# A graph and attention layer on one core: update-phase loads cut to 32 and 64 rows, tail and copies reordered, and node-phase work placed on other engines

## The diff under test

Node phase: the bias `b1` is no longer added by VectorE from a copy on 128 partitions; TensorE adds a product of one row (ones by the bias), and ScalarE copies the result out. The product of far key features moves from VectorE to GpSimd, which already does that of the queries. A tile of `x` is loaded one tile earlier. Update phase: a unit's loads are cut into DMAs whose first dimension is 32 or 64 rows, where some had a first dimension of 4 or 2 (`head_a`, `plain`, `tail`): 16 DMAs a unit where there were 6. They wait on three sets of semaphores instead of two; `head_a` is loaded once both products of its unit are made, the rest once the unit is attended, and each half of `head_b` can be used for itself. On ScalarE `root2(f)` and `scale_z(f)` stand ahead of the two `spread` copies, on VectorE `centre_z(f)` ahead of `head(t + 1, 0)`. Stores of the last, partly filled tile are cut in two (48 and 5 rows) in the node and the combine phase.

```diff
@@ line 108 @@
 
+def row_parts(r):
+
+    return [(0, P)] if r == P else [(0, EVEN), (EVEN, LAST)]
+
+
 def tile_rows(t):
@@ line 375 @@
                 def body(t, i, p, r, nr):
+                    pool.wait_ge(k_ready, t + 1)
+                    if known(t, 1):
+                        pool.wait_ge(q_far, t)
+                    nc.gpsimd.tensor_tensor(kv[p][0:r, :, FAR:FAR + HQ], kv[p][0:r, :, 0:HQ], kv[p][0:r, :, HQ:HD], ALU.mult).then_inc(far_ready, 1)
                     pool.wait_ge(q_scaled, t + 1)
+                    pool.wait_ge(far_ready, t + 1)
                     if known(t, 2):
@@ line 388 @@
                 sp.dma_start(wqkv[:, :, :], a["wqkvT"].rearrange("(c k) f -> k c f", c=2)).then_inc(weights_in, 16)
-                sp.dma_start(b1_all[:, :], rows(a["b1"], P, HID)).then_inc(weights_in, 16)
+                sp.dma_start(b1_row[:, :], rows(a["b1"], 1, HID)).then_inc(weights_in, 16)
                 sp.dma_start(bqk_all[:, :], rows(a["bqkv"], P, 2 * D)).then_inc(weights_in, 16)
@@ line 402 @@
                     sp.wait_ge(xn_ready, t + 1)
-                    ahead = t + 2 if not isinstance(t, int) or t + 2 < NT else None
-                    if ahead is not None:
-                        n = LAST if isinstance(t, int) and t == NT - 3 else P
-                        sp.dma_start(x_in[p][0:n, :], x_d[bass.ds(ahead * P, n), :]).then_inc(x_loaded[p], 16)
+                    if isinstance(t, int) and t == 0:
+                        sp.dma_start(x_in[0][:, :], x_d[2 * P:3 * P, :]).then_inc(x_loaded[0], 16)
                     sp.dma_start(d["xn"][bass.ds(t * P, r), :], xn[p][0:r, :]).then_inc(xn_stored[p], 16)
+                    if known_before(t, NT - 3):
+                        n = LAST if isinstance(t, int) and t == NT - 4 else P
+                        sp.wait_ge(xn_ready, t + 2)
+                        sp.dma_start(x_in[1 - p][0:n, :], x_d[bass.ds((t + 3) * P, n), :]).then_inc(x_loaded[1 - p], 16)
                     sp.wait_ge(xT_ready, t + 1)
@@ line 411 @@
                     sp.wait_ge(p_ready, t + 1)
-                    sp.dma_start(d["proj"][bass.ds(t * P, r), :], proj[p][0:r, :]).then_inc(p_stored[p], 16)
+                    for r0, r1 in row_parts(r):
+                        sp.dma_start(d["proj"][bass.ds(t * P + r0, r1 - r0), :], proj[p][r0:r1, :]).then_inc(p_stored[p], 16)
                     if known(t, 1):
@@ line 418 @@
                 for p in range(2):
-                    for stored in (xn_stored, xT_stored, p_stored):
+                    for stored in (xn_stored, xT_stored):
                         sp.wait_ge(stored[p], 16 * ((NT + 1 - p) // 2))
+                    sp.wait_ge(p_stored[p], 16 * ((NT + 1 - p) // 2 + 1 - p))
                     sp.wait_ge(qT_stored[p], 32 * ((NT + 1 - p) // 2))
@@ line 474 @@
                                             bqk_all[0:r, :].rearrange("n (h e) -> n h e", h=2 * H), ALU.add).then_inc(raw_ready, 1)
-                    dve.wait_ge(p_done, t + 1)
-                    if known(t, 2):
-                        dve.wait_ge(p_stored[p], 16 * i)
-                    nc.vector.tensor_tensor(proj[p][0:r, :], ps_p[0:r, :], b1_all[0:r, :], ALU.add).then_inc(p_ready, 1)
                     if more:
@@ line 495 @@
                     dve.wait_ge(k_ready, t + 1)
-                    nc.vector.tensor_tensor(kv[p][0:r, :, FAR:FAR + HQ], kv[p][0:r, :, 0:HQ], kv[p][0:r, :, HQ:HD], ALU.mult).then_inc(far_ready, 1)
                     dve.wait_ge(k_copied, t + 1)
                     products(nc, kv[p], feat[p], r).then_inc(feat_ready, 1)
-                    dve.wait_ge(far_ready, t + 1)
                     dve.wait_ge(feat_ready, t + 1)
@@ line 563 @@
 
+                def copy_proj(t, i, p, r):
+                    act.wait_ge(p_done, t + 1)
+                    if known(t, 2):
+                        act.wait_ge(p_stored[p], 16 * i)
+                    nc.scalar.activation(proj[p][0:r, :], ps_p[0:r, :], ACT.Copy).then_inc(p_ready, 1)
+
                 def copy_qT(t, n, i, p, r):
@@ line 585 @@
                     nc.scalar.activation(norm[0:r, :], ssq[0:r, :], ACT.Sqrt, scale=SCALE * SCALE).then_inc(norm_ready, 1)
+                    copy_proj(t, i, p, r)
                     act.wait_ge(k_ready, t + 1)
@@ line 681 @@
                     for k in range(2):
-                        last = nc.tensor.matmul(ps_p[0:r, :], xT[p][:, k, 0:r], w1a[:, k, :], start=(k == 0), stop=(k == 1))
-                    last.then_inc(p_done, 1)
+                        nc.tensor.matmul(ps_p[0:r, :], xT[p][:, k, 0:r], w1a[:, k, :], start=(k == 0), stop=False)
+                    nc.tensor.matmul(ps_p[0:r, :], c["ones"][0:1, 0:r], b1_row[:, :], start=False, stop=True).then_inc(p_done, 1)
                     if nr:
@@ line 1077 @@
         xT_in = [l.sem(f"xT_in{p}") for p in range(2)]
-        head_in = [l.sem(f"head_in{p}") for p in range(2)]
+        a_in = [l.sem(f"a_in{p}") for p in range(2)]
+        b_in = [[l.sem(f"b_in{p}{k}") for k in range(2)] for p in range(2)]
         tail_in = [l.sem(f"tail_in{p}") for p in range(2)]
@@ line 1139 @@
 
-                def load_unit(g):
+                def lanes_of(g):
+                    return [(0, PER * WIDE)] if g < NU else [(h, LAST) for h in range(PER)]
+
+                def load_a(g):
 
-                    p, w, j = g % 2, width_of(g), g % 2 * 2
-                    row = BLOCKS * H * WIDE
-                    for lanes in ([range(PER)] if w == WIDE else [[h] for h in range(PER)]):
-                        h, n = lanes[0], len(lanes) * w
-                        for half in range(2):
-                            to = head_b[p][half * HD:(half + 1) * HD, :, :, :].rearrange("f b h n -> f b (h n)")[:, :, h * WIDE:h * WIDE + n]
-                            sp.dma_start(to, bass.AP(tensor=qT_d.tensor, offset=features(LINES - 1, j, h, g), ap=[[row, HD], [LINES * row, FB], [1, n]])).then_inc(head_in[p], 16)
-                        to = head_a[p][:, :, :].rearrange("f h n -> f (h n)")[:, h * WIDE:h * WIDE + n]
-                        sp.dma_start(to, bass.AP(tensor=qT_d.tensor, offset=features(0, j, h, g), ap=[[row, LINES], [row, HD], [1, n]])).then_inc(head_in[p], 16)
-                    sp.dma_start(plain[p][:, 0:w], bass.AP(tensor=qT_d.tensor, offset=features(0, j, 0, g), ap=[[WIDE, PER], [row, HD], [1, w]])).then_inc(tail_in[p], 16)
+                    p, row, j = g % 2, BLOCKS * H * WIDE, g % 2 * 2
+                    for h, n in lanes_of(g):
+                        for line in range(LINES):
+                            to = head_a[p][line * HD:(line + 1) * HD, :, :].rearrange("f h n -> f (h n)")[:, h * WIDE:h * WIDE + n]
+                            sp.dma_start(to, bass.AP(tensor=qT_d.tensor, offset=features(line, j, h, g), ap=[[row, HD], [1, n]])).then_inc(a_in[p], 16)
+
+                def load_b(g):
+
+                    p, row, j = g % 2, BLOCKS * H * WIDE, g % 2 * 2
                     for k in range(2):
-                        sp.dma_start(tail[p][:, k, 0:w], bass.AP(tensor=qT_d.tensor, offset=features(0, j + k, 0, g), ap=[[WIDE, 2], [row, TW], [1, w]])).then_inc(tail_in[p], 16)
+                        for h, n in lanes_of(g):
+                            for half in range(2):
+                                to = head_b[p][half * HD:(half + 1) * HD, 2 * k:2 * k + 2, :, :].rearrange("f b h n -> f b (h n)")[:, :, h * WIDE:h * WIDE + n]
+                                sp.dma_start(to, bass.AP(tensor=qT_d.tensor, offset=features(LINES - 1 + 2 * k * LINES, j, h, g),
+                                                         ap=[[row, HD], [LINES * row, 2], [1, n]])).then_inc(b_in[p][k], 16)
+
+                def load_tail(g):
+
+                    p, w, row, j = g % 2, width_of(g), BLOCKS * H * WIDE, g % 2 * 2
+                    for h in range(PER):
+                        at = features(0, j, h, g)
+                        sp.dma_start(plain[p][h * HD:(h + 1) * HD, 0:w], bass.AP(tensor=qT_d.tensor, offset=at, ap=[[row, HD], [1, w]])).then_inc(tail_in[p], 16)
+                        k, half = h // 2, h % 2 * TW
+                        sp.dma_start(tail[p][half:half + TW, k, 0:w], bass.AP(tensor=qT_d.tensor, offset=at, ap=[[row, TW], [1, w]])).then_inc(tail_in[p], 16)
 
@@ line 1157 @@
                 load_xT(0)
-                load_unit(0)
+                load_b(0)
+                load_a(0)
+                load_tail(0)
                 load_xT(1)
                 load(0)
-                load_unit(1)
+                load_b(1)
+                load_a(1)
+                load_tail(1)
                 load(1)
@@ line 1172 @@
                     f = finishing(t)
+                    if t + 2 < NU + 2:
+                        sp.wait_ge(s["heads_made"], 2 * t + 2)
+                        load_a(t + 2)
                     if t + 2 < NT:
@@ line 1181 @@
                         sp.wait_ge(s["attended"], t + 1)
-                        load_unit(t + 2)
```

(27 more changed lines are left out.)

## The program it belongs to

```python
xn = layernorm(x)
# graph layer: the first product of an edge is split: xn @ W1[:256] per node, edge_attr @ W1[256:] per edge
e = relu(concat(xn[src], edge_attr) @ W1 + b1) @ W2 + b2
agg = segment_sum(e, dst) / max(count, 1)
y = relu(concat(xn, agg, u) @ W3 + b3) @ W4 + b4 + xn
gnn = layernorm(y) * gamma + beta
# attention of 8 heads of 32 features, with pairs of features of q and of k as a second-order term
q, k, v = xn @ Wqkv.T + bqkv                      # q, k are then normalized per head
y = 0.5 * sum_ij qn_i qn_j S_ij + scale**2 * sum_i qn_i T_i + scale**4 * V
mix = (y[1:] / y[0]) @ Wproj.T + bproj
x = x + gnn + mix
x = x + layernorm(x + moe(layernorm(x)))           # the last norm has its own gamma and beta
```

## The kernel as it stood

| what | before |
|---|---|
| median of 3 runs | 1764.42 us (1762.07 to 1772.44) |
| profiled execution, its own time | 1764.86 us |
| span of the profiled execution | 1763.2 us |
| mean granted TensorE clock | 0.912 |
| PE busy | 1489.0 us, 84% |
| DVE busy | 1072.8 us, 61% |
| ACT busy | 679.1 us, 39% |
| POOL busy | 658.3 us, 37% |
| DMA moved | 288.53 MB, mean 164 GB/s |

### Profiler output for the unedited kernel

One profiled execution on the slowest core, in us unless ns is written; L12 is line 12 of the kernel. 1 busy time (PEld: TensorE's weight loads), 2 busy tenths in 40 slices (PEclk: granted clock), 3 DMA queues, 4 the chain that ended last, 5 costly groups with the idle time before them and its releaser, 6 DMA issues. The chain is left out here.

```text
span 1763.2 us, 28399 instructions
## 1 busy us (share of the span) xinstructions
PE 1489.0 (84%) x8220; PEld 917.1 (52%) x8221; DVE 1072.8 (61%) x2198; ACT 679.1 (39%) x1446; POOL 658.3 (37%) x673
## 2 busy tenths in 40 slices
PE   5888885899999999998578888888878179999786
PEld 3334332333333333332467776777766079999632
DVE  4888884566666666665456667666666534444266
ACT  1545453444444444444234444444443023333232
POOL 3323223777777777775000000100001512222274
PEclk9999996999999999999789999899998579999955
DMA  3232323988888888885545555555552378222154
GB/s 93 75 104 85 103 82 101 326 263 260 263 260 262 263 262 261 264 260 168 133 114 139 138 147 151 145 143 138 139 144 61 116 248 284 68 71 71 52 155 133
DMA packets 158141, 288.53 MB, mean 164 GB/s; under 512 B 28520, under 2 KB 103517, under 8 KB 158061
## 3 DMA queue, kind: packets, MB, share of 16 engines
q1 hardware_dynamic: 106204, 147.03, 28.3%
q0 software_dynamic: 42640, 132.14, 23.6%
q10 hardware_dynamic: 9216, 8.39, 1.6%
HBM read 241.78 MB, written 45.69 MB: 163 GB/s over the span
## 5 line engine op out<-in xcount | busy, mean ns | idle before, releaser
L824 POOL DMA_INDIRECT e_hid<-proj_kept,n_src x416 | 396.0, 952 | 143.2 <-issue 136.8
L839 PE MATMUL e_ps_h<-n_w1b,e_attr 128*128 128x512 f32 x832 | 392.8, 611 | 26.0 <-DVE e_hid L921 13.7
L921 DVE TENSOR_TENSOR e_hid<-e_ps_h,e_hid 128x1024 f32<-128x1024 f32 x207 | 252.3, 1223 | 154.3 <-PE e_ps_h L839 98.9
L953 ACT ACTIVATE e_hid<-e_hid 128x1024 f32<-128x1024 f32 x207 | 218.6, 1056 | 297.9 <-DVE e_hid L921 293.7
L839 PEld LDWEIGHTS e_ps_h<-n_w1b,e_attr 128*128 128x128 f32 x832 | 148.4, 190 | 273.1 <-issue 170.9
L1690 POOL DMA_INDIRECT rows_kept<-u_z,u_row x50 | 50.1, 1002 | 488.2 <-DVE u_row L1606 467.1
L1491 DVE TENSOR_TENSOR u_head_b<-u_head_a,u_head_b 128x2048 f32<-128x2048 f32 (+1 forms) x52 | 112.0, 2158 | 120.6 <-ACT u_head_b L1387 120.5
L1958 ACT ACTIVATE m_hT<-m_ps_h,w_b 128x128 f32<-128x128 f32 x256 | 73.0, 368 | 200.0 <-PE m_ps_h L1919 200.0
L1201 PE MATMUL u_ps_h<-u_xT,v_w 128*128 128x128 f32 (+1 forms) x800 | 144.1, 310 | 1.2 <-DVE u_aggT L1482 1.2
L379 POOL TENSOR_TENSOR a_qs<-a_qs 128x128 f32<-128x128 f32 (+1 forms) x25 | 74.0, 2960 | 173.3 <-ACT a_qs L591 173.3
L1919 PEld LDWEIGHTS m_ps_h<-m_zT,m_w_tile 128*128 128x128 f32 x1024 | 127.5, 196 | 5.0 <-DVE m_zT L1986 1.8
(11 more groups left out here) (298 smaller groups left out, 2082.2 us busy)
## 6 DMA issues: line engine op xcount, KB each, us to landing
e_attr<-in_attrT SPq DMA_DIRECT2D x34, 768.0 KB, 6.1
u_head_b<-qT_kept SPq DMA_DIRECT2D x48, 512.0 KB
w_w<-in_ew SPq DMA_DIRECT2D x32, 512.0 KB, 5.6
u_head_a<-qT_kept SPq DMA_DIRECT2D x24, 512.0 KB
m_z<-rows_kept ACTq DMA_DIRECT2D x64, 128.0 KB, 2.1
outs_kept<-m_y POOLq DMA_DIRECT2D x64, 128.0 KB, 2.2
e_hid<-proj_kept,n_src POOLq DMA_INDIRECT x416, 3.8
proj_kept<-a_proj SPq DMA_DIRECT2D x24, 256.0 KB, 2.0
```

Source lines behind the costliest of these rows:

```text
L824: nc.gpsimd.indirect_dma_start(out=hid[slot][0:r, lane, :], out_offset=None, in_=d["proj"][:, :], in_offset=bass.IndirectOffsetOnAxis(ap=c ...
L839: last = nc.tensor.matmul(ps_h[j][0:r, lane % 2, :], attr[p][:, at:at + r], w1b[:, :], start=True, stop=True)
L921: last = nc.vector.tensor_tensor(hid[slot][:, 2 * j:2 * j + 2, :], ps_h[j][:, :, :], hid[slot][:, 2 * j:2 * j + 2, :], ALU.add)
L953: last = nc.scalar.activation(hid[slot][:, 2 * j:2 * j + 2, :], hid[slot][:, 2 * j:2 * j + 2, :], ACT.Relu)
```

## Timing with the edit

The kernel now needs 4.2% less time.

The kernel takes 1692.22 us (median of 4 runs, 1691.59 to 1692.73) against 1764.56 before: a ratio of 0.9584, with a 95% interval of 0.9558 to 0.961. The profiled execution took 1691.59 us, its span is 1689.9 us, the mean granted clock 0.930 (0.912 before).

What follows compares the result with a forecast made beforehand. The prediction took both changed phases to be bound mainly by TensorE, with waits. It summed 8 (node phase) + 40 (wait for z) + 7 (first tail load) = 55 us off 1764, so 1709 us, range 1680 to 1742.

Steps and rivals of the forecast that it cites:

- 40 us for TensorE's wait for z: Update phase: the wait for z is 60 us over 25 tiles; part comes back, so two thirds, 40 us, are gained.
- 7 for a wait at the start of the update phase: Update phase: 7 of the 10.7 us that TensorE waited once for the first tail load are gained.
- 8 in the node phase: Node phase: 0.3 us a tile, 8 us in all, as TensorE becomes the bound just below the present period.
- the change removes both causes: Update phase: z no longer follows ScalarE's copies, and loads become even ones, ending the causes of TensorE's wait for z.
- this very chain: Update phase: VectorE's products still follow z and ScalarE's first copy, delaying the next tile's quotient, for which TensorE waits.
- the 47 forecast: Update phase: the gains of 40 us from the wait for z and 7 from the first tail load.
- TensorE was to become the bound: Node phase: the bias row adds 0.94 us a tile, taking TensorE from about 8.4 to 9.3 us.

## Review

### Why the prediction was right, and where its steps failed

The forecast was 1709 us, in a range of 1680 to 1742; 1692.2 came out. It added 40 us for TensorE's wait for z (the normed tile that TensorE transposes), 7 for a wait at the start of the update phase and 8 in the node phase, 55 in all; 72.3 came off.

**The main cause** is the shape of the update phase's loads. Cut into DMAs with a first dimension of 32 or 64 rows, with ScalarE's and VectorE's order as before and even issued where they were, they take the update phase from 498.9 to 377.4 us; the new order, which the change made as well, gives 49.4 us of this back. Before, with a first dimension of 4 (`head_a`, 512 KB a unit, and `plain`) and 2 (`tail`), the issue of a `tail` load by SyncE took 5.0 us in the median and up to 10.2, and ScalarE waited 97.5 us for head loads. Either group put back in its old shape costs much: `head_a` alone 56.9 us of the phase in the trace of its slowest run, `plain` and `tail` alone 62.5 in that of its quickest. The two add up to 119.4, beside 122.1 for all of it (498.9 to 376.8), so little seems left for the finer semaphores and the cut of `head_b` into halves, which both runs kept and which were never tried by themselves. By the medians of the whole kernel they are 41 and 81 us (1674.95 us with `head_a` old, beside which 10.6 us were won in the node phase; 1725.24 with the other two old, without the slowest of six runs; 1644.71 with neither). The Trainium skill, DMA: Bandwidth & Descriptors, section "Why a DMA increments its semaphore by 16 and not by 1", says that a DMA issued this way runs on the largest number up to 16 that divides the slowest dimension (the first one here) on both sides, and on the lowest-numbered engines: 4 and 2 for these, 16 for the new ones. The traces agree in the direction: between 900 and 1200 us the loads of `xT`, whose shape was never changed, landed 8.6 us after their issue before the change, 2.1 with all loads cut and that order, and 16.9 with `head_a` alone put back. What one engine carried was not seen in any of them. My estimate from this rule, that the bytes on the fullest engine count and only above TensorE's own pace, gave 392 us at most for `head_a` alone, and 433.7 were measured; so why each half costs so much is open. Nor is it one mechanism that can be read off the issues: with `head_a` alone put back they stayed short (0.49 us in the median for `tail`) and SyncE waited for TensorE again. A first dimension of 8 was not tried.

**The step "the change removes both causes" failed**: it took z's place behind ScalarE's two copies of query products for one of two causes of the 60 us for which TensorE waited for z, the late loads for the other. With the new order (z ahead of the copies) and the old loads the phase took 494.3 us, 4.6 less than before. With the new loads the order makes it worse: 426.2 us with it, 376.8 without. z was waited for only because the copies ahead of it waited for loads: with these in time TensorE does not wait for z at all. Moved ahead, it makes the copies wait for the projection, then VectorE's products, then the quotient of the attention, for which TensorE waits 39.1 us instead of 7.2. The prediction named this very chain as what would give part back, and let it cost 20 us of the 60; it had it as a remainder of a good move, where the move itself was the loss.

**The mis-sized term** is the clock, which the sum did not hold. Idle time fell by 44.4 us, close to the 47 forecast. That is luck: the wait for z less the new wait for the quotient gave 28 us where 40 were forecast, and the first tail load (10.7) with a copy of ScalarE's (5.7) gave 16 where 7 were. But TensorE's busy time fell too, from 413.3 to 385.0 us for the same instructions, as the granted clock of the phase went from 0.91 to 0.98. That is the mean over stretches at 2.4 GHz and at 1.2; after the change the trace still has both, in one tile (start us, us, instruction):

```profile
1018.44 0.61 PE L1243 MATMUL u_ps_h<-u_xT,v_w 128*128 128x128 f32 x4
...
1020.35 1.06 PE L1243 MATMUL u_ps_h<-u_xT,v_w 128*128 128x128 f32 x4
```

```profile
1018.40:1019.10 0.70, 0.70 (x8) 0.70 (x7) 0.62 (x5) 0.70 (x4) 0.00 (x0) 1.00 0.80 158
...
1020.30:1021.50 1.20, 1.20 (x8) 1.20 (x7) 1.17 (x4) 0.00 (x0) 0.00 (x0) 0.50 0.00 0
```

The same four products took 0.61 us where the granted clock was 1.00, the upper level, and 1.06 where it was 0.50, the lower one, and TensorE had stood idle for 1.86 us shortly before, waiting for the quotient. With the new loads and the copies ahead of z, almost without waits, the clock was 1.00 and the same work took 371.5 us. So 28 us, more than a third of the gain of the phase, are clock, and over the kernels that were run the phase's clock is higher where TensorE is idle for less: 0.91 and 0.93 with 86 us idle, 0.96 with 45, 0.98 with 41, 1.00 with 5. That the waits themselves brought the clock down was not tried apart from the rest.

**Node phase**: the size was half of the forecast (8 forecast, 4.0 from first to last long product of key features), the reason was wrong. TensorE was to become the bound by the 0.94 us a tile (1.12 measured) of the one-row product that now adds the bias. Leaving that product out changed the phase from 231.6 to 231.0 us. The loop that goes from VectorE over ScalarE's squares and back is the bound: VectorE lost 18 us of work, and 27.0 us of waiting for the squares (3.0 before) and 10.1 for the key copy came up. Making the squares ahead of two other copies on ScalarE took the wait for them to 9.3 us and the phase to 220.9 us; only then was TensorE busy for 217.2 of 220 us. Moving the product of far key features from VectorE to GpSimd was worth nothing that shows (231.4 us with it undone); with it came the wait for the key copy. The prediction left out that `x` is loaded a tile earlier: VectorE's wait for it, 9.3 us, is gone, and as no run undid this alone, its share in the 4.0 us is open.

**Left out**: the last, narrow tile of 53 nodes. Its two units became 40 DMAs each instead of 15, and TensorE waited 8.2 us for `tail` loads among them, more than the 6.8 us that the stretch behind the phase lost. With the new loads and the copies ahead of z the same wait is 11.8 us, and that stretch 89.6 us instead of 85.1: the narrow tile gives back some of what the new shapes win. With the old loads and the new order it is 79.3 us, as against 78.3 before.

### What to carry to other kernels

Before an order is changed because an engine waits, ask what the engine ahead of it waits for: two causes in a row look like two causes of equal rank, and a run with each alone is what parts them. A DMA issue that takes microseconds (here up to 10.2) beside an issuing engine that waits for nobody is a sign of late loads; look at the first dimension of each. The sign can be missing: with `head_a` alone in its old shape issues were short, and the time from issue to landing and ScalarE's wait for the loads (44.9 us) showed it. And where TensorE is idle now and then, count its clock into what a removed wait brings.

### What was not expected of the hardware

- The shape of loads that are a third of the bytes set the pace of a phase: its 67 to 68 MB went through at 136 GB/s before, and at 178 with the new shapes and the order of before, though a unit's DMAs rose from 6 to 16.
- GpSimd's product of 128x128 elements took 0.46 us for the keys and 3.06 for the queries, after the change, in one tile:

```profile
151.36 0.46 POOL L387 TENSOR_TENSOR a_kv<-a_kv 128x128 f32<-128x128 f32 x1 [4.59 <-DVE a_kv L506]
...
151.72 4.43 DVE L739 TENSOR_TENSOR a_feat<-a_kv 128x4096 f32<-128x4096 f32 x1 [0.44 <-ACT a_kv L605]
...
153.39 3.06 POOL L392 TENSOR_TENSOR a_qs<-a_qs 128x128 f32<-128x128 f32 x1 [1.57 <-ACT a_qs L609]
```

The short one began ahead of VectorE's long product, the long one during it, and it ends at 156.45 us, 0.30 behind the end of VectorE's at 156.15. Before the change it ended 0.31 behind (157.25 and 156.94), and in all 25 tiles of both traces it is 0.30 to 0.32. So the 3.06 us look not like slow work but like standing until VectorE is done. The Trainium skill, SBUF — State Buffer, section "SBUF: two separate sides", says that a VectorE operation with two inputs in SBUF and a GpSimd operation that reads SBUF hold the port pair that they share as an exclusive lock, the first to start for its whole length; these ends agree with that. Here a product of this size cost GpSimd 0.46 us where it started ahead of such an operation and about 3 us where it started 1.7 us into one. GpSimd's spans are rough, and no run was made for this alone.
